# Reordering the query-key stage: queries kept ahead of the low part of x, the first tile's turn and key products moved up

### Which function is being tuned?

```python
x = L0_attn_x                                    # (2, 2048, 256), float32
x = x + 0.5 * ffn(layernorm(x), ...)             # three cycles of a small gated network
x = x + attn(layernorm(x), Wqkv_w, Wqkv_b, proj, out_w, out_b)
x = x + 0.5 * ffn(layernorm(x), ...)

# inside attn, 16 heads of 16:
qkv = (x @ Wqkv_w.T + Wqkv_b).reshape(b, l, 3, H, DH)
# of each query and key: its features exp(x_dash - diag - stab) + EPS, with
x_dash = einsum('bhld,md->bhlm', xh, proj)
diag = 0.5 * sum(xh * xh, axis=-1)               # the norm
# stab: for keys the maximum over all positions of log_feat = x_dash - diag
# then local attention within a window of 128, corrected by a global linear attention
```

### What was edited?

On TensorE, the first tile's turn moves ahead of the third layer of the last job, and the first tile's key products go into the last turn of the feed-forward's loop, ahead of the last gate product. On ScalarE, the first high part moves ahead of the last third-layer activation. On VectorE, each step keeps the queries before it takes the low part of the next tile. ScalarE's deviations for the tiles finished late (a square root of 4 columns) move from the start of a step to the step before, ahead of its last logs. `project` is moved out of `on_tensor`, and is otherwise unchanged.

```diff
                         for n in range(JOBS + 3):
+                            if first and n == JOBS + 2:
+                                stage["first_keys"](pe)
                             if 3 <= n < JOBS + 3:
                                 gate_product(n - 3)
+                            if first and n == JOBS + 1:
+                                stage["first_turn"](pe)
                             if 2 <= n < JOBS + 2:
                                 third_layer(n - 2)
...
-                            if first and n == JOBS + 1:
-                                stage["first_turn"](pe)
...
                             if 3 <= n < JOBS + 3:
                                 gates(n - 3)
+                            if first and n == JOBS + 1:
+                                stage["x_highs"](act, 0)
                             if 2 <= n < JOBS + 2:
...
+                    def first_keys(pe):
+                        pe.wait_ge(weights_done, 2)
+                        pe.wait_ge(x_low_ready, 2)
+                        project(pe, 0, 0)
+
...
                         for n in range(STAGES):
-                            pe.wait_ge(x_low_ready, 2 * (n + 1))
-                            project(n, 0)
+                            if n > 0:
+                                pe.wait_ge(x_low_ready, 2 * (n + 1))
+                                project(pe, n, 0)
                             if n + 1 < STAGES:
                                 turn(pe, n + 1)
-                            project(n, 1)
+                            project(pe, n, 1)
                             logs(n, 0)
                             norms(n)
                             logs(n, 1)
...
-                        x_highs(act, 0)
                         for n in range(STAGES):
-                            if 1 <= n < len(std_parts):
-                                deviations(act, n)
                             if n < STAGES - TILES_B:
                                 shift(TILES_B + n)
                             square(n, 0)
...
                             square(n, 1)
                             keep_logs(n, 0)
                             high(n, 1)
+                            if n + 1 < len(std_parts):
+                                deviations(act, n + 1)
                             keep_logs(n, 1)
...
                             keep(n, 0)
                             if late < STAGES:
                                 late_finish(late, range(0, 2))
+                            keep(n, 1)
                             if n + 1 < STAGES:
                                 x_lows(dve, n + 1)
-                            keep(n, 1)
                             if late < STAGES:
                                 late_finish(late, range(2, BLK_T))
```

More of the change, by code:

```diff
@@ L1090, in first_turn, with project @@
                         turn(pe, 0)
-                    def on_tensor(pe):
[L1093 to L1104, removed]
+                    def project(pe, n, which):
+                        tokens = slice(n * TILE, (n + 1) * TILE)
+                        w = (w_k, w_q)[which]
+                        for i in range(HALVES):
+                            u = 4 * n + 2 * which + i
+                            if u >= 3:
+                                pe.wait_ge(kept, u - 2)
+                            for k in range(HALVES):
+                                for j, (part, x_part) in enumerate(((0, x_high), (1, x_high), (0, x_low))):
+                                    m = nc.tensor.matmul(bank(u), w[part][:, k, i * P:(i + 1) * P], x_part[:, k, tokens],
+                                                         start=(k == 0 and j == 0), stop=(k == HALVES - 1 and j == 2))
+                            m.then_inc(product, 1)
+                    def first_keys(pe):
+                        pe.wait_ge(weights_done, 2)
+                        pe.wait_ge(x_low_ready, 2)
+                        project(pe, 0, 0)
+                    def on_tensor(pe):
                         def logs(n, i):
@@ L1312, in projections @@
                     stage.update(sync=on_sync, stores=stores, gpsimd=on_gpsimd, low_parts=low_parts, feature_weights=feature_weights, feature_bias_product=feature_bias_product, prepare=prepare,
-                                 weights_high=weights_high, weights_low=weights_low, feature_bias=feature_bias, tensor=on_tensor, first_turn=first_turn,
+                                 weights_high=weights_high, weights_low=weights_low, feature_bias=feature_bias, tensor=on_tensor, first_turn=first_turn, first_keys=first_keys,
                                  deviations=deviations, x_highs=x_highs, scalar=on_scalar, aggregate=aggregate,
```

### What did one profiled run look like?

How to read it: one execution, slowest core, us unless ns; L and a number is a source line. 1 busy time by engine, 2 the same in 40 slices (tenths; PEclk the granted TensorE clock), 3 DMA queues, 4 the chain that set the end, 5 groups by cost and what they waited for, 6 DMA issues and landing times. The chain is left out here.

```text
span 1167.8 us, 39643 instructions
## 1 busy us (share of the span) xinstructions
PE 1039.3 (89%) x17006; PEld 682.6 (58%) x17006; DVE 738.6 (63%) x1705; ACT 669.0 (57%) x1321; POOL 172.9 (15%) x193
## 2 busy tenths in 40 slices
PE   4999978999769999999999999999999996999983
PEld 2454434444337777777777677777777774454441
DVE  5386896875535656666565656566666655078586
ACT  4676867654335455454545454545545453696786
POOL 2200000222231212121211221121212110000000
PEclk9999978888868999999999999999999998999987
DMA  6000000444521111111111111111111100000112
GB/s 224 1 1 1 1 1 19 166 177 174 186 69 39 35 32 43 26 49 26 45 30 40 34 46 29 40 35 31 44 26 49 26 4 2 0 1 1 36 38 72
DMA packets 87005, 55.47 MB, mean 48 GB/s; under 512 B 54704, under 2 KB 79280, under 8 KB 85680
## 3 DMA queue, kind: packets, MB, share of 16 engines
q1 hardware_dynamic: 86832, 52.95, 15.0%
HBM read 27.50 MB, written 25.17 MB: 45 GB/s over the span
## 5 line engine op out<-in xcount | busy, mean ns | idle before, releaser
L1977 DVE TENSOR_TENSOR feats<-pair,gmask 128x1024 f32<-128x1024 f32 x120 | 147.0, 1225 | 146.9 <-PE pair L1643 146.9
L1861 ACT ACTIVATE probs<-pair 128x1024 f32<-128x1024 f32 x120 | 122.1, 1018 | 158.7 <-PE pair L1719 158.0
L1957 DVE TENSOR_REDUCE neg_max<-pair 128x4 bf16<-128x640 f32 (+1 forms) x128 | 103.8, 811 | 51.8 <-PE pair L1595 39.6
L360 PE MATMUL ffn_ps<-ffn_act,packed 128*128 128x512 f32 x192 | 101.7, 654 | 0.0
L1476 POOL TENSOR_TENSOR qf_low<-qf,qf_high 128x512 f16<-128x512 f32 x32 | 37.3, 1167 | 390.3 <-ACT qf_high L1846 390.3
L322 PE MATMUL ffn_ps<-xn_ch,packed 128*128 128x512 f32 x192 | 93.0, 608 | 0.0
L1643 PE MATMUL pair<-qf_high,kf_high 32*128 32x128 f16 x992 | 90.3, 215 | 1.7 <-DVE v_ext L1928 1.1
L1643 PE MATMUL pair<-qf_high,kf_low 32*128 32x128 f16 x992 | 90.0, 215 | 0.0
L1643 PE MATMUL pair<-qf_low,kf_high 32*128 32x128 f16 x992 | 90.0, 215 | 0.0
L1670 PE MATMUL ps_local<-probs,v_ext 128*32 128x128 f32 x1984 | 68.3, 278 | 9.4 <-ACT probs L1861 7.7
L1719 PE MATMUL pair<-q_high,k_mix 32*128 32x128 f16 x992 | 70.6, 217 | 0.0
(11 more groups left out here) (256 smaller groups left out, 2445.5 us busy)
## 6 DMA issues: line engine op xcount, KB each, us to landing
log_blk<-log_k SPq DMA_DIRECT2D x32, 256.0 KB, 3.0
x_tok<-L_attn_x_dram SPq DMA_DIRECT2D x8, 512.0 KB, 8.4
k_strips<-qk_split SPq DMA_DIRECT2D x32, 128.0 KB, 2.3
q_strips_high<-qk_split SPq DMA_DIRECT2D x32, 128.0 KB, 2.3
q_strips_low<-qk_split SPq DMA_DIRECT2D x32, 128.0 KB, 2.3
log_k<-ffn_yz SPq DMA_DIRECT2D x4, 1024.0 KB, 3.9
log_k<-ffn_y_next SPq DMA_DIRECT2D x4, 1024.0 KB, 4.2
k_mix<-k_strips SPq DMA_DIRECT2D x32, 128.0 KB, 3.0
```

The source lines that it names most:

```text
L360: nc.tensor.matmul(ps2[:, :], w2[:, k, :], act1[:, k, :], start=(k == 0), stop=(k == MCH - 1)).then_inc(l2_done, 1)
L1861: nc.scalar.activation(probs[:, g, :, :, :].rearrange("p h s q -> p (h s q)"), src.rearrange("p h s q -> p (h s q)"), ACT.Exp)\
L1957: nc.vector.tensor_reduce(neg_max[:, GS * half:GS * (half + 1), ROWS * rows:ROWS * (rows + 1)] .rearrange("p g b -> p b g"), pairs[Q_PAIR[ ...
L1977: m = nc.vector.tensor_tensor(feats[:, g, :, :, :].rearrange("p h s q -> p h (s q)"), src.rearrange("p h s q -> p h (s q)"), flat(gmask[:, ...
```

### What were the times without the change?

| | before |
|---|---|
| time, median of 3 runs | 1167.67 us (1163.69 to 1170.62) |
| the profiled execution | 1169.5 us, span 1167.8 us |
| TensorE matmul busy over the span | 1039.3 us (89%) |
| VectorE, ScalarE, GpSimd busy | 738.6, 669.0, 172.9 us |
| granted clock, mean over the span | 0.944 |
| 181.0 to 191.3 us: TensorE busy, granted clock | 6.06 us, 0.83 |
| 191.3 to 206.0 us (first step): the same | 13.75 us, 0.85 |
| 236.0 to 251.0 us: the same | 14.05 us, 0.79 |
| 251.0 to 266.0 us: the same | 14.05 us, 0.89 |
| 296.0 to 311.0 us: the same | 14.92 us, 0.77 |

### Did it help?

The kernel now needs 1.4% less time.

The changed kernel took 1150.57 us, the median of 4 runs (1148.38 to 1151.29), against 1169.14 us for the kernel before, run beside it: a ratio of 0.9859, 95% interval 0.9824 to 0.9894. The profiled execution took 1151.29 us, with a span of 1149.5 us.

The account below looks back on a forecast made before the run. The prediction took TensorE to set the pace in the query-key stage, busy 14.05 of 15.00 us in a middle step. Six steps x 0.9 = 5.4 us, counted as 4 us after the clock: 1167.7 - 4 = 1163.7 us, between 1159 and 1168.5.

Parts of the forecast that it names:

- The norms wait for the square of the queries, and keeping the queries first closes most of that wait: Query-key middle steps: the square starts about 0.9 us earlier and the gap closes; six steps give 5.4 us.
- Some of this goes to a lower clock, since idle time becomes work: Query-key steps: of the 5.4 us some goes to a lower granted clock, leaving 4 us.
- Nothing of the early start survives: Start of the query-key stage: keys can begin about 2.2 us earlier, but the first step's gap remains; no gain.
- The late shift of ScalarE: First step: ScalarE's shift of 3.18 us, which ran in the wait of 2.27 us, comes behind its last gates.
- Slower if the clock takes back all 5.4 us: Query-key steps: clock takes back 5.4 us, late shift costs 2 to 3 us: 1170.5 us; slower over 0.5%: chance 0.06.

### Why was the prediction wrong: the clock went up, not down?

The main cause: the new order of VectorE closes a gap, mostly of 0.95 us, in which TensorE stood idle ahead of the norms, in four of the seven steps that had one, and with the gap goes the fall of TensorE's clock that had followed it. The granted clock over the eight steps rose from 0.83 to 0.95, and 13.3 of the 17.2 us saved there are matmul time. Two runs show it. With VectorE's order changed alone, the kernel before went from 1167.8 to 1152.4 us. With the order left as it was and the gap filled with four useless products in each step, it went to 1154.0 us, at a clock of 0.97 (ratios 0.9887 and 0.9902, intervals 0.9856 to 0.9918 and 0.9877 to 0.9927).

Point by point:

- *The norms wait for the square of the queries, and keeping the queries first closes most of that wait.* Right in mechanism; the size came out partly by luck. About 0.9 us in six steps, 5.4 us, was predicted; the waits of the norms fell from 8.3 to 2.6 us, by 5.7. But only four gaps closed wholly, one of them of 2.31 us, and three steps kept 0.87 us.
- *Some of this goes to a lower clock, since idle time becomes work.* This is the step that failed, and it failed in its sign: it took 1.4 us off the gain (5.4 to 4 us), and the steps instead gained 13.3 us of matmul time. It took the lower clock as the price of load. The trace of the kernel before already spoke against it: the clock of the steps was 0.77 to 0.89, while the attention, where TensorE is as busy as in the steps (94% of 618 us, against 93% of 122.75 us), had 1.00. And in a middle step it was at 1.00 through the query products, 512 columns each, and went to half (1.2 instead of 2.4 GHz) just behind the idle gap of 0.95 us and the norms, 16 products of 8 columns each in 1.95 us; in the other steps it fell within 3 us of the norms' start, in some while they still ran. A quartet of log products then took 1.92 us instead of 1.02, a key product 0.61 instead of 0.38. So a step shrank by 2.33 us on average (15.80 to 13.47), not by 0.9. The Trainium skill's page "TensorE: Matmul & The Clock Gate" has this direction (Part 1: The HAM clock gate): "the default state is throttled, and activity releases the throttle"; its section on HAM oscillation tells of a loop whose waits throttle it in every turn. The trace agrees in direction, with seven falls behind seven gaps. The waits in that example of the Trainium skill last several microseconds. Here a gap of 0.95 us with the norms behind it was already followed by a fall.
- *Nothing of the early start survives.* Right in the time, as far as runs that leave 4 us either way can tell: with the early start alone the kernel took 1168.6 us, a ratio of 0.9995 (0.9961 to 1.0029). The reason given was half right. The late shift of ScalarE was there: it began 8.11 us after the last reciprocal of the feed-forward that both kernels share, where it had begun 5.91 us after it. But the first step did not stay where it was: with the early start alone the first square of the keys came 1.07 us earlier after that reciprocal, and the norms 1.09 us. The first keys were reckoned at 4 us; in the trace of before they ran mostly at the lower clock and took 4.35 us, started early they ran at the full clock and took 2.75 us.
- *The moved deviations* (a small square root of ScalarE, placed earlier) were given no time, and alone they made 1166.1 us, a ratio of 0.9989 (0.9962 to 1.0016).
- *Slower if the clock takes back all 5.4 us.* This rival had the same wrong sign.

Not all of the gain arrived. In its first 40 us the attention ran at a clock of 0.58, before at 0.70, and from its first product to the second feed-forward it took 660.47 us, before 657.90: 2.6 us given back. Why the clock came up later there was not tried.

What stays open: with VectorE's order put back, the changed kernel still took 1162.3 us, about 5 us under the kernel before (ratio 0.9957, 0.9930 to 0.9983), though neither of the two remaining parts gave this alone. The two ratios multiplied, 0.9984, are not far outside that interval and have spreads of their own, so part of the 5 us may be spread. In its trace four gaps of seven were followed by a fall, not seven, which fits the main cause; why the other three were not followed by one, though two of them lasted 1.66 and 1.43 us, no run here tells. Nor is one execution like another: 13 of the kernel before took 1161.8 us, at a mean clock of 0.954 over the whole kernel, to 1174.3 us, at 0.938, and the traces show one of each kernel. Whether a gap would do it without the narrow products of the norms behind it was not tried either.

### What carries over to other kernels?

Where a step is bound by TensorE and the granted clock is below 1, look at what TensorE did just before each fall: a short wait beside narrow products can cost far more in the clock behind it than it lasts. Such a wait is priced as its own length and the slow stretch behind it: here 5.7 us of waits were closed, and with them went 13.3 us of matmul time, more than twice as much. If the chain behind the wait can't be shortened, a few useless wide products put into the gap are a quick test of whether the clock is at stake, and here were worth about 11 us by themselves (ratio 0.9902), although they left four shorter gaps.

### What was not expected of the hardware?

More work on TensorE made the kernel faster: with 32 products added to the kernel before, 105.56 us of TensorE's time were busy in the eight steps instead of 114.33 us, since the clock was 0.97 instead of 0.83. And the falls are not strictly tied to the length of the gap: a gap of 0.87 us was followed by one three times of three in the changed kernel, but one time of four with VectorE's order changed alone.
